# A reordered pipeline fill: fewer warm-up products, weights loaded from ScalarE's queue, and batch 0's second norm, q and k moved forward

**Trace summary.** How to read it: one execution, slowest core, us unless ns; L and a number is a source line. 1 busy time by engine, 2 the same in 40 slices (tenths; PEclk the granted TensorE clock), 3 DMA queues, 4 the chain that set the end, 5 groups by cost and what they waited for, 6 DMA issues and landing times.

```text
span 612.9 us, 21520 instructions
## 1 busy us (share of the span) xinstructions
PE 599.4 (98%) x5526; PEld 558.5 (91%) x5526; DVE 544.3 (89%) x2117; ACT 545.8 (89%) x1656; POOL 499.2 (81%) x1065
## 2 busy tenths in 40 slices
PE   8999999999999999999999999999999999999976
PEld 8898999999999999999999999999999999999764
DVE  4889999999999999999999999999999999998763
ACT  4469999999999999999999999999999999998995
POOL 4588888889888888988888988888898888896773
PEclk9999999999999999999999999999999999999999
DMA  8367667656767666766765676766676676645551
GB/s 291 104 174 185 166 169 182 179 167 180 189 153 189 171 166 171 194 159 167 188 171 168 175 186 162 183 173 166 173 191 159 169 185 169 172 122 139 139 122 36
DMA packets 55751, 102.70 MB, mean 168 GB/s; under 512 B 9761, under 2 KB 10018, under 8 KB 55714
## 3 DMA queue, kind: packets, MB, share of 16 engines
q1 hardware_dynamic: 55714, 102.28, 63.5%
HBM read 35.13 MB, written 8.39 MB: 71 GB/s over the span
## 4 chain that ended last, share of the span: by engine, by line
PE 88%; DVE 4%; POOL 2%; issue 2%; ACT 2%; SPq 1%; DMA 0%; DVEq 0%; POOLq 0%; ACTq 0%
PE ps_front L372 48%; PE ps_t L381 16%; PE ps_ctx L436 9%; PE ps_s L415 9%; PE ps_front L381 2%; PE ps_t L429 1%; POOL probs L1140 1%; ACT probs L676 1%; SPq L255 1%; DVE masked L877 1%; PE ps_front L580 1%; PE ps_s L372 0%; DMA kq_stack<-kq 0%; PE ps_s L399 0%; POOL neg_max L1131 0%
## 5 line engine op out<-in xcount | busy, mean ns | idle before, releaser
L1140 POOL TENSOR_SCALAR probs<-probs,inv_sum 128x256 f32<-128x256 f32 x512 | 251.7, 504 | 29.7 <-DVE inv_sum L887 29.4
L676 ACT ACTIVATE probs<-masked,neg_max 128x256 f32<-128x256 f32 x512 | 258.0, 515 | 4.8 <-POOL neg_max L1131 3.9
L877 DVE CUSTOM_DVE_ANT_0 masked<-ps_s,mask 128x256 f32<-128x256 f32 x512 | 194.6, 418 | 13.7 <-PE ps_s L415 5.6
L381 PE MATMUL ps_t<-ident,probs 128*128 128x128 f32 x1024 | 134.3, 273 | 1.9 <-POOL probs L1140 1.3
L381 PEld LDWEIGHTS ps_t<-ident,probs 128*128 128x128 f32 x1024 | 115.1, 141 | 3.8 <-POOL probs L1140 2.4
L415 PE MATMUL ps_s<-kq_stack 96*128 96x256 f32 x504 | 112.6, 305 | 2.0 <-DMA kq_stack<-kq 1.4
L676 ACT ACTIVATION_READ_ACCUMULATOR probs<-masked,neg_max 128x1 f32 x512 | 105.2, 206 | 0.0
L691 ACT ACTIVATE attn_t_first<-ps_t 128x512 f32<-128x512 f32 x128 | 75.8, 592 | 22.6 <-PE ps_t L381 22.6
L1131 POOL TENSOR_SCALAR neg_max<-row_max 128x2 f32<-128x2 f32 x256 | 58.7, 229 | 40.2 <-DVE row_max L877 23.9
L415 PEld LDWEIGHTS ps_s<-kq_stack 96*128 96x128 f32 x504 | 77.1, 191 | 4.0 <-DVE row_max L877 2.6
L691 ACT ACTIVATE attn_t_last<-ps_t 128x512 f32<-128x512 f32 x128 | 77.9, 611 | 0.2 <-PE ps_t L381 0.2
(11 more groups left out here) (127 smaller groups left out, 1632.1 us busy)
## 6 DMA issues: line engine op xcount, KB each, us to landing
kq_stack<-kq SPq DMA_DIRECT2D x384, 128.0 KB, 2.4
xt_sb<-xt SPq DMA_DIRECT2D x32, 256.0 KB, 4.0
x_sb<-x SPq DMA_DIRECT2D x32, 256.0 KB, 3.3
adjt_sb<-adjt SPq DMA_DIRECT2D x32, 256.0 KB, 4.1
adjq_sb<-adjq SPq DMA_DIRECT2D x32, 256.0 KB, 2.8
mask<-adjq_sb SPq DMA_DIRECT2D x32, 256.0 KB, 2.3
out<-out_sb SPq DMA_DIRECT2D x31, 256.0 KB, 2.7
w_raw<-w SPq DMA_DIRECT2D x2, 256.0 KB, 4.0
```

What stands on the lines that cost most here:

```text
L381: end = nc.tensor.transpose(dst[:, f, t * P:t * P + P], src[:, t, f * P:f * P + P], ident[:, :])
L676: end = nc.scalar.activation(probs[p][:, t, :], masked[p][:, t, :], ACT.Exp, bias=neg_max[:, p, t:t + 1], scale=SCALE2, accum_out=row_sum[ ...
L877: end = v.tensor_tensor_reduce(out=masked[p][:, t, :], in0=ps_s[g % 2][:, t, :], in1=mask[m][:, t, :], scale=1.0, scalar=LOWEST, op0=ALU.m ...
L1140: end = gp.tensor_scalar(probs[p][:, t, :], probs[p][:, t, :], inv_sum[:, p, t:t + 1], 0.0, ALU.mult, ALU.add)
```

**Timings so far.**

| | before |
|---|---|
| median of 3 runs | 614.48 us |
| profiled execution | 614.73 us |
| its span | 612.9 us |
| TensorE (PE) busy | 599.4 us, 98% of the span |
| VectorE (DVE) busy | 544.3 us, 89% |
| ScalarE (ACT) busy | 545.8 us, 89% |
| GpSimd (POOL) busy | 499.2 us, 81% |
| chain that ended last: PE | 88% |
| PE busy, 0 to 5 us | 3.37 us |
| PE busy, 20 to 25 us | 4.65 us |
| PE busy, 35 to 40 us | 4.49 us |
| DVE busy, 15 to 20 us | 3.31 us |
| DVE busy, 25 to 30 us | 4.80 us |
| DMA share and rate, 5 to 10 us | 0.99, 374 GB/s |

**Reference program.**

```python
h = relu(layernorm(x))
deg = sum(adj, -1)
x = x + relu(concat([h, (adj @ h) / max(deg, 1e-6)]) @ W.T)
h = relu(layernorm(x))
q, k, v = h @ Wq.T + bq, h @ Wk.T + bk, h @ Wv.T + bv      # 8 heads of 32
p = softmax((q @ k.T) * 32**-0.5 * (adj + adj))            # per head
x = x + (p @ v) @ Wo.T + bo
```

**Patch.** Only the fill's order is changed; the loop, the operations and their sizes are the same. The first group of warm-up products has 6 instead of 10, and the 8 ahead of the first neighbour product are gone. ScalarE issues the loads of the first layer's weights and of wq from its own queue. On TensorE, batch 0's neighbour input stands ahead of batch 1's means, batch 0's second transposition ahead of batch 1's neighbour product, and the bias product behind q and k. ScalarE and VectorE get matching orders; ScalarE's degrees of batch 0 stand behind its high part and its self copy.

```diff
@@ -38,7 +38,7 @@
 FIRST_PAIR = 2
 
 
-WARM_FIRST, WARM_MEANS, WARM_NEIGHBOURS = 10, 10, 8
+WARM_FIRST, WARM_MEANS = 6, 10
 
 
 DIRECT = 4
@@ -303,14 +303,12 @@
             def fill():
 
                 load_xt(number(0))
-                load_weights(s_w_nbr, (w_raw[:, W0 + T:WQ, :], w0[:, T:, :]))
                 load_x(number(0))
                 load_adjt(number(0))
-                load_weights(s_w_self, (w_raw[:, W0:W0 + T, :], w0[:, :T, :]))
                 load_xt(number(1))
+                load_x(number(1))
                 load_adjq(number(0))
-                load_x(number(1))
-                load_weights(s_w_qk, (w_raw[:, WQ:WQ + T, :], wq), (w_raw[:, WK:WK + T, :], wk))
+                load_weights(s_w_qk, (w_raw[:, WK:WK + T, :], wk))
                 load_adjt(number(1))
                 load_adjq(number(1))
                 load_weights(s_bv, (bv_sb[:, :], bv))
@@ -587,19 +585,18 @@
                 warm(WARM_FIRST)
                 first_means(number(0))
                 warm(WARM_MEANS)
+                neighbour_input(number(0))
                 first_means(number(1))
-                neighbour_input(number(0))
                 self_product(number(0))
-                warm(WARM_NEIGHBOURS)
                 neighbours(number(0))
                 neighbour_input(number(1))
                 self_product(number(1))
                 first_means(number(2))
+                second_norm_transposed(number(0))
                 neighbours(number(1))
-                second_norm_transposed(number(0))
-                output_bias()
                 queries(number(0))
                 keys(number(0))
+                output_bias()
                 neighbour_input(number(2))
                 self_product(number(2))
                 scores(number(0), 0)
@@ -769,17 +766,20 @@
 
             def fill():
 
+                nc.scalar.dma_start(w_raw[:, W0 + T:WQ, :], w0[:, T:, :]).then_inc(s_w_nbr, 16)
+                nc.scalar.dma_start(w_raw[:, W0:W0 + T, :], w0[:, :T, :]).then_inc(s_w_self, 16)
+                nc.scalar.dma_start(w_raw[:, WQ:WQ + T, :], wq).then_inc(s_w_qk, 16)
                 act.wait_ge(s_w_nbr, 16)
                 rounded_weights(W0 + T, WQ)
                 first_norm_hi(number(0))
                 act.wait_ge(s_w_self, 16)
                 rounded_weights(W0, W0 + T)
+                neighbour_input_hi(number(0))
                 act.wait_ge(s_w_qk, 16 * 2)
                 rounded_weights(WQ, WK)
-                degrees(number(0))
-                neighbour_input_hi(number(0))
                 first_norm_hi(number(1))
                 self_copy(number(0))
+                degrees(number(0))
                 rounded_weights(WK, WV)
                 degrees(number(1))
                 neighbour_input_hi(number(1))
@@ -788,11 +788,11 @@
                 rounded_weights(WV, WO + T)
                 second_norm_hi(number(0))
                 first_norm_hi(number(2))
-                act.wait_ge(s_bias_ready, 1)
-                nc.scalar.activation(out_bias[:, :], ps_ctx[:, 0, :], copy).then_inc(s_bias_copied, 1)
                 act.wait_ge(s_bqk, 16 * 2)
                 queries_hi(number(0))
                 keys_hi(number(0))
+                act.wait_ge(s_bias_ready, 1)
+                nc.scalar.activation(out_bias[:, :], ps_ctx[:, 0, :], copy).then_inc(s_bias_copied, 1)
                 neighbour_input_hi(number(2))
                 self_copy(number(2))
                 degrees(number(2))
@@ -1002,21 +1002,21 @@
                 weight_remainders(W0 + T, WQ, 1)
                 first_norm_lo(number(0))
                 weight_remainders(W0, W0 + T, 2)
-                centre(number(1))
                 first_statistics(number(1))
                 neighbour_input_lo(number(0))
+                centre(number(1))
+                first_norm_lo(number(1))
+                weight_remainders(WQ, WK, 3)
                 degree_inverses(number(0))
-                weight_remainders(WQ, WK, 3)
-                first_norm_lo(number(1))
                 first_layer_sum(number(0))
                 residual(number(0))
                 second_statistics(number(0))
                 neighbour_input_lo(number(1))
+                second_norm(number(0))
                 weight_remainders(WK, WV, 4)
                 dve.wait_ge(s_bv, 16)
                 v.tensor_copy(bv_wide[:, :, :], bv_sb[:, :].unsqueeze(2).to_broadcast([P, T, P]))\
                   .then_inc(s_bv_wide, 1)
-                second_norm(number(0))
                 degree_inverses(number(1))
                 centre(number(2))
                 second_norm_lo(number(0))
```

**Estimate beforehand.** TensorE, busy 98% of the span, was taken to pass the fill's change to the end nearly whole: -1.1 us for earlier q and k, +1.46 for the neighbour product, so 614.48 + 0.3, about 614.8 us, between 612.7 and 616.8.

**Effect.** The edit cost 0.67% of the run time.

| | before | after |
|---|---|---|
| median, five runs each | 614.48 us | 618.44 us |
| lowest and highest | 614.02, 614.90 | 617.93, 620.41 |
| ratio after/before, 95% interval | | 1.0067 [1.0052, 1.0082] |
| profiled execution | 614.73 us | 618.44 us |
| its span | 612.9 us | 616.7 us |

What follows compares the result with a forecast made beforehand.

Steps and rivals of the forecast that it cites:

- The first: In the fill on TensorE, batch 0's second transposition comes at about 21.0 us instead of 22.08, q and k about 1.1 earlier.
- where 2 had been forecast: Batch 0's neighbour product on TensorE, starting at 14.91 us before the change, should start about 2 us earlier.
- for which 1.1 had been forecast: Batch 0's first-layer sum, at 16.47 us before, comes about 1.1 us earlier, as its degrees now stand late on ScalarE.
- The second term: Batch 1's neighbour product, now behind the second transposition on TensorE, adds 1.46 us to all that follows q and k.
- The idea that this product hides the wait for the split: Batch 1's neighbour product on TensorE fills the wait for the split of batch 0's transposed norm.
- The third: The gap opened on TensorE ahead of the second transposition only turns removed work into waiting; the sum charges nothing for it.
- slow case: The gap on TensorE may return products to 0.23 us pace for some microseconds, giving about 616.5 us.
- A gap of some 3 us had been forecast: On TensorE, ahead of batch 0's second transposition, a gap of some 3 us opens.

**Why the prediction was wrong.**

The prediction was 614.8 us with a range up to 616.8; measured were 618.44. Its sum had three terms.

The first said that the second transposition of batch 0 comes 1.1 us earlier, at 21.0 us, because the early stage is shorter. This step failed: it came at 22.20 instead of 22.08 us. The adjacency product of batch 0 did start about 1.4 us earlier (13.31 against 14.67), where 2 had been forecast. But the first-layer sum behind it, for which 1.1 had been forecast, came 0.28 us earlier (16.19 against 16.47), because it waited for ScalarE's degrees, which the change had moved back. And even so the statistics of the second norm were ready at 19.01 instead of 19.53 us and gained nothing, since the path now ran elsewhere, through GpSimd. The early stage began no sooner: VectorE's first statistics, which wait for the first x, started at 6.28 us against 6.16. Batch 1's means now stand between the neighbour input and the self product, so the self product ended some 0.3 us later than before although the neighbour input had started 0.4 us sooner; ScalarE's copy of it started at 14.13 against 13.79 us, and GpSimd waits for that copy before it begins batch 1 (15.14 against 14.80). There GpSimd also took 1.45 us instead of 0.94 to scale the adjacency, so its remainder of batch 1 ended at 20.27 instead of 19.48. (VectorE's residual addition, with both inputs in SBUF, ran in that stretch, from 17.10 to 17.81 us; whether it is what held GpSimd up was not tested.) The factor of batch 0's second norm stands behind that in GpSimd's list and waited 1.3 us although its statistics were ready. The prediction had read this list and assumed that all of it would move together by 1.1 us; it had not followed the one wait by which batch 1's part of the list hangs on batch 0's self copy.

The second term was one product more behind the transposition, 1.46 us, for all that follows q and k. Its size was right. With the gap filled by warm-up products, so that the clock stayed up there, the first scores started at 31.96 against 30.20 us, 1.76 late: about 1.4 for the product, 0.08 for the transposition and 0.2 of wait for the split, the high part and remainder of the transposed norm. The time was 616.32 against 614.67 us, 1.65 more. The idea that this product hides the wait for the split was right too, but it gained nothing: before the change the bias product had stood in that wait, and it now stands behind q and k, where it hides nothing. So q came 0.29 us later (24.45 against 24.16), although the wait was filled. Putting only the neighbour product back in front left TensorE 1.63 us idle ahead of q and took the time only to 617.45 us.

The third was that the opened gap costs nothing, with the lower clock kept as a slow case of 616.5 us. This step failed as well. A gap of some 3 us had been forecast, and 3.24 came, in part by luck: TensorE's work in front of it ended at 18.96 us, 1.1 us sooner than the same work before, and the transposition behind it was 1.2 us later than forecast. After the gap the granted clock was 0.55 and 0.77 for 5 us, so that some 17 single matmuls started 0.21 us apart instead of 0.12. Filling the gap with warm-up products took 1.10 us off the start of the first scores and 2.1 us off the median. The mechanism was named and its price, 1.7 us above the forecast, about right, but it was left out of the sum, and the slow case was worked out from a transposition that comes 1.1 us earlier. The Trainium skill, TensorE: Matmul & The Clock Gate, section HAM oscillation, says that idle gaps between bursts of matmuls let the clock drop and that the next burst pays for it; the trace agrees, with 0.55 after 3.24 idle us. It is not certain in one execution, though: with all loads on one queue TensorE idled 3.35 us and the clock stayed at 1.00 behind the gap.

The main cause, then: batch 0's second transposition was put in front of batch 1's neighbour product although its input, behind GpSimd's list, was not ready any sooner. With this swap alone in the kernel before, nothing else changed, the time was 617.60 us against 614.67, 2.9 of the 4.0 us. It costs one product's time on a TensorE that is busy 97% of the span, and the hole that it opens lets the clock fall. The parts do not simply add up: taking back this swap alone in the changed kernel gave 1.0 us, since the bias product was still behind q and k; with both back in their old places, which is TensorE's old order from the neighbour product to k, the time was 616.33 us, 2.1 less than the changed kernel and 1.8 more than the kernel before. With ten warm-up products at the start as well it was 615.91, and with the smaller gap filled too, all else as changed, 615.48 us, with the ratio 1.0008 [0.9996, 1.0020] to the kernel before. Neither of these last two steps is clear of the noise by itself. So what else was changed, the loads from two queues and the orders of ScalarE and VectorE among it, brings no gain and no clear loss; the first scores came 0.35 us late in it.

Open is the end of the span. In the changed kernel's profile 1.2 of the 3.8 us arise at the last batch, where one issue of twelve copies took 2.12 us where most take 0.6, and the last copy landed late. Long series of these copies at the last batch (9.54, 9.51 and 9.19 us) were seen in three profiles and short ones (8.01 to 8.28) in the other seven; what makes one issue long was not tested. How much of the median it makes is not known.

**What to carry to other kernels.**

Before a product is moved behind another one to bring that one forward, follow the second one's input back through every engine's list, and above all through the waits that tie a later batch's work to an earlier batch's buffer; if its input does not come earlier, the move adds the first one's time and opens a hole. A hole on TensorE can cost more than its length, as the clock may fall behind it; useless products put into the hole show in one experiment what part the clock has. Count what already hides a wait before something else is put there to hide it.

**What the runs showed of the hardware.**

Whether the clock falls after a gap differs from execution to execution: it fell after 2.27 and 3.24 idle us and not after 3.35. It also fell at 40.2 us in one profile, 1.2 us behind the end of an idle time of 1.04 us with others before it, and to 0.50 from 597.5 to 600 us in three others (the gap filled; the neighbour product back in front; all loads on one queue), where the last batch's scores come with waits between them. When it rises at the start differs too: the same twenty warm-up instructions between the means took 2.39 or 2.40 us in eight profiles, and 2.67 and 3.64 in two others, while the granted-clock column read 1.00 throughout; there the pace of the matmuls is the better witness.

GpSimd held VectorE up. Two scalings of x by VectorE, SBUF to SBUF, took 0.73 us with GpSimd idle, and 2.17 us when GpSimd split the adjacency at the same time (the factor of the second norm put ahead of the split). The first of the two ended at 21.04 us, 0.14 behind GpSimd's first operation (20.90), and the second at 22.39, 0.15 behind its next (22.24). That looks like a wait for whole instructions and not like a slower pace. The Trainium skill, SBUF — State Buffer, section Who interferes with whom, states it so: the two engines share one pair of ports, a `tensor_scalar` of VectorE can take it, and who comes second waits until the other's instruction is over. The trace agrees that one waits out the other's instruction, with 2.17 us against 0.73; it was VectorE that waited, although its first scaling is recorded 0.06 us ahead of GpSimd's first operation (20.22 against 20.28). An engine moved off the critical path by reordering can thus come back onto it through its neighbour.
